# An expert layer behind an attention layer on one core: the first blocks' routing weights moved behind the last norm, and the second block list read two blocks later

## The diff under test

The first list's weights are computed in two parts. `share` now stands behind the last norm's `apply`, and `weigh` leaves the list of `route` events: its three operations stand in the run-in, behind the staging of block 2's weights. Block 1's weights are staged in the run-in too, ahead of block 1's rows. The second list is multiplied, read and finished in step 8 instead of step 6; PE's `list_late` gets a wait for the bias additions of blocks 0 to 7, since its output shares a PSUM bank with theirs. On POOL the waits for the stored `H` and the zeroed spare rows move from gather 4 to the first scatter, and gather 16 (the first that needs the second list) moves behind scatter 8.

```diff
@@ schedule()
-                    (14, "finish"), (14.2, "stage"), (14.3, "share"), (14.4, "weigh")):
+                    (14, "finish"), (14.2, "stage"), (19, "share")):
@@ PLACE: the events from o_transpose of the last sequence on move up by two, share goes to the last place
@@ POOL
                 pool.wait_ge(lists_ready, 1)
-                pool.wait_ge(h_stored, 16 * B)
-                pool.wait_ge(dump_in, 32)
                 for j in range(XRING, AHEAD):
                     gather(j)
                 for j in range(NBLK):
+                    if j + AHEAD < NBLK and j + AHEAD != EARLY:
+                        gather(j + AHEAD)
+                    if j == 0:
+                        pool.wait_ge(h_stored, 16 * B)
+                        pool.wait_ge(dump_in, 32)
+                    pool.wait_ge(y_weighted, j + 1)
+                    pool.indirect_dma_start(out, ..., Y[j % 2], None, compute_op=ALU.add)
                     if j + AHEAD == EARLY:
                         pool.wait_ge(tokens_ready, 2)
                         pool.wait_ge(lists_ready, 2)
                         pool.wait_ge(x2_stored, 32 * B)
-                    if j + AHEAD < NBLK:
                         gather(j + AHEAD)
-                    pool.wait_ge(y_weighted, j + 1)
-                    pool.indirect_dma_start(out, ..., Y[j % 2], None, compute_op=ALU.add)
@@ DVE, route events
                         elif part == "stage":
                             dve.wait_ge(w1_in, 16 * (E + 2))
                             stage(0, 0)
-                            stage(1, 1)
                         elif part == "share":
                             share(0)
-                        elif part == "weigh":
-                            for i in range(3):
-                                weight_tags(wtag[:, :, :, i, :], 0, i).then_inc(wtags_ready, 1)
@@ DVE, route_late and step
-                    elif j0 == 6:
+                    elif j0 == 8:
                         finish_late()
...
-                    if isinstance(j0, int) and j0 == 6:
+                    if isinstance(j0, int) and j0 == 8:
                         read_late()
@@ DVE, run-in
+                stage(1, 1)
                 take_tokens(1, 1)
                 stage(2, 0)
+                for i in range(3):
+                    weight_tags(wtag[:, :, :, i, :], 0, i).then_inc(wtags_ready, 1)
                 dve.wait_ge(late_gated, 1)
@@ PE, second_layer
-                    if isinstance(j, int) and j == 7:
+                    if isinstance(j, int) and j == 9:
                         pe.wait_ge(late_read, 1)
@@ PE, list_late
+                    pe.wait_ge(y_biased, 8)
                     pe.wait_ge(late_tagged, 5)
```

More of the change, by code:

```diff
@@ L266 @@
     ('o_transpose', 1): (
-        676, 698, 905, 908, 1036, 1039, 1142, 1143),
+        676, 698, 905, 908, 1036, 1039, 1140, 1141),
     ('proj_out',): (
-        707, 714, 912, 914, 1045, 1047, 1144, 1145),
+        707, 714, 912, 914, 1045, 1047, 1142, 1143),
     ('out_norm', 'stats'): (
-        717, 926, 1054, 1146),
+        717, 926, 1054, 1144),
     ('out_norm', 'moments'): (
-        729, 931, 1055, 1147),
+        729, 931, 1055, 1145),
     ('out_norm', 'rstd'): (
-        735, 932, 1062, 1149),
+        735, 932, 1062, 1147),
     ('out_norm', 'apply'): (
-        741, 939, 1073, 1150),
+        741, 939, 1073, 1148),
     ('gate_transpose',): (
@@ L282 @@
     ('route',): (
[L283 removed]
+        1088, 1092, 1106, 1117, 1118, 1120, 1125, 1129, 1131, 1132, 1134, 1135, 1136, 1137, 1139, 1146, 1149),
 }
@@ L724, in _ @@
                 for j in range(NBLK):
+                    if j + AHEAD < NBLK and j + AHEAD != EARLY:
[4 more added lines that the diff above has]
+                    pool.wait_ge(y_weighted, j + 1)
+                    pool.indirect_dma_start(out, bass.IndirectOffsetOnAxis(ap=slot_dest[:, j:j + 1], axis=0), Y[j % 2], None,
+                                            compute_op=ALU.add).then_inc(scattered[j % 2], 16)
                     if j + AHEAD == EARLY:
```

3 lines of the change are left out of this document (removed).

## What the kernel has to compute

```python
h = _L0_tok_ref(x, ...)
h = h + _L0_attn_ref(_layernorm(h), ...)
h = h + _L0_ffn_ref(_layernorm(h), ...)

def _L0_ffn_ref(x, gate_w, w1, b1, w2, b2):      # 2048 tokens x 192, 8 experts, 768 hidden
    logits = xf @ gate_w.T
    probs = softmax(logits)
    top_w, top_i = top_k(probs, 2)
    top_w = top_w / (sum(top_w) + 1e-09)
    ...                                          # every token goes to its two experts
    hidden = gelu(padded @ w1 + b1)
    out = hidden @ w2 + b2
    final[pt] += out[se, pos] * pw               # weighted, added back to the token
```

## Baseline

| | us |
|---|---|
| runs | 606.5, 608.1, 609.6 (median 608.1) |
| the profiled execution, its own time | 606.86 |
| its span, first to last instruction | 605.1 |
| PE (matmul) busy | 519.0 (86%) |
| DVE busy | 428.1 (71%) |
| ACT busy | 336.8 (56%) |
| POOL busy | 226.6 (37%) |
| chain that ended last | PE 61%, DVE 19%, issue 6%, POOL 5%, DMA 4%, ACT 3% |

### Its profile

How to read it: one execution, slowest core, us unless ns; L and a number is a source line. 1 busy time by engine, 2 the same in 40 slices (tenths; PEclk the granted TensorE clock), 3 DMA queues, 4 the chain that set the end, 5 groups by cost and what they waited for, 6 DMA issues and landing times.

```text
span 605.1 us, 11868 instructions
## 1 busy us (share of the span) xinstructions
PE 519.0 (86%) x3482; PEld 314.0 (52%) x3483; DVE 428.1 (71%) x927; ACT 336.8 (56%) x790; POOL 226.6 (37%) x282
## 2 busy tenths in 40 slices
PE   0558899995999999999997997459979999999991
PEld 0224223532334333444243333048979999999991
DVE  3579998894888999898679989984675344334420
ACT  1224676773788798788987877125342234423430
POOL 6892230423360233201422420022455565665542
PEclk9979999996999999999999999679998999999996
DMA  4282151129130338321313559287222333233321
GB/s 117 61 122 54 34 83 17 37 55 127 47 68 21 63 66 101 49 67 28 80 34 90 93 79 295 69 264 233 41 47 39 56 50 59 46 52 54 44 28 20
DMA packets 42252, 45.24 MB, mean 75 GB/s; under 512 B 10419, under 2 KB 37045, under 8 KB 42198
## 3 DMA queue, kind: packets, MB, share of 16 engines
q0 software_dynamic: 12864, 19.97, 19.4%
q1 hardware_dynamic: 29334, 24.62, 18.6%
HBM read 17.88 MB, written 7.70 MB: 42 GB/s over the span
## 4 chain that ended last, share of the span: by engine, by line
PE 61%; DVE 19%; issue 6%; POOL 5%; DMA 4%; ACT 3%; DVEq 1%; SPq 1%; POOLq 0%; ACTq 0%
PE psum L1390 11%; PE psum L1531 11%; PE psum L1508 8%; DVE MX L1188 6%; PE psum L1451 5%; PE psum L1458 5%; PE psum L1443 4%; PE psum L1515 4%; DVE arena L1202 3%; PE psum L1480 3%; POOL H L667 3%; PE psum L1427 2%; PE psum L1415 2%; ACT arena L825 2%; DMA arena<-MRM 1%
## 5 line engine op out<-in xcount | busy, mean ns | idle before, releaser
L825 ACT ACTIVATE arena<-psum 128x512 f32<-128x512 f32 x384 | 205.4, 616 | 50.5 <-PE psum L1451 28.2
L1188 DVE TENSOR_REDUCE MX<-psum 128x1 f32<-128x512 f32 x192 | 123.1, 680 | 21.2 <-PE psum L1443 20.6
L1202 DVE SCALAR_TENSOR_TENSOR arena<-arena 128x1024 f32<-128x1024 f32 x96 | 117.0, 1239 | 10.3 <-ACT arena L825 10.1
L1390 PE MATMUL psum<-arena 128*17 128x512 f32 x768 | 103.4, 611 | 11.9 <-DVE arena L1202 9.4
L732 POOL DMA_INDIRECT result<-T,slot_dest x39 | 65.4, 1677 | 65.7 <-DVE T L1318 64.5
L572 POOL DMA_DIRECT2D KS<-arena x72 | 36.9, 514 | 118.8 <-ACT arena L806 55.0
L1458 PE MATMUL psum<-KS,QS 96*128 96x512 bf16 x192 | 65.9, 385 | 1.1 <-ACT arena L825 0.9
L711 POOL DMA_INDIRECT xg_sb<-x_rows,slot_token x39 | 40.0, 1025 | 67.2 <-DVE slot_token L1123 38.1
L858 ACT ACTIVATE arena<-psum,b_sb 128x128 f32<-128x128 f32 x120 | 32.2, 397 | 55.5 <-PE psum L1515 55.5
L1443 PE MATMUL psum<-late_stacks,arena 96*128 96x512 bf16 x144 | 52.2, 403 | 8.9 <-DMA late_stacks<-arena 7.5
L1451 PE MATMUL psum<-arena,late_stacks 98*128 98x512 bf16 x144 | 52.6, 387 | 8.0 <-DMA arena<-MRM 6.5
(11 more groups left out here) (221 smaller groups left out, 743.8 us busy)
## 6 DMA issues: line engine op xcount, KB each, us to landing
late_stacks<-arena POOLq DMA_DIRECT2D x72, 64.0 KB, 3.7
QS<-arena SPq DMA_DIRECT2D x72, 64.0 KB, 3.6
KS<-arena POOLq DMA_DIRECT2D x72, 64.0 KB, 3.5
arena<-w SPq DMA_DIRECT2D x8, 576.0 KB, 9.6
arena<-arena SPq DMA_DIRECT2D x54, 64.0 KB, 3.8
arena<-w SPq DMA_DIRECT2D x8, 384.0 KB, 7.5
x_rows<-X SPq DMA_DIRECT2D x4, 384.0 KB, 4.0
result<-H SPq DMA_DIRECT2D x4, 384.0 KB, 4.6
```

Source lines behind the costliest of these rows:

```text
L825: act.activation((P1, P2)[ps][:, n % PRING, :], s, ACT.Exp, scale=(QSCALE, SIM_SCALE)[ps]).then_inc(done, 1)
L1188: dve.tensor_reduce(MX[:, g % 2, CT * i + c:CT * i + c + 1], slot(k), AX_X, ALU.max).then_inc(freed[k % RING], 1)
L1202: dve.scalar_tensor_tensor(p, p, 1.0, p, ALU.is_ge, ALU.mult).then_inc(masked, 1)
L1390: last = pe.matmul(acc[ps][32 * i:32 * i + VW, :], V[b][:, c, GH * (g % GB) + i, :], (P1, P2)[ps][:, n % PRING, :], start=c == 0, stop=c = ...
```

## Measured

New time over old: 0.9925, so faster.

The changed kernel takes 603.14 us in the median of 6 runs (601.99 to 603.88); the kernel before took 607.74 in 6 runs beside it (605.43 to 609.67). The ratio is 0.9925 [0.99, 0.995], about 4.6 us or 0.75%. So it is faster, by a little, as forecast (602.2, 599.8 to 605.0). The two terms behind the forecast came out unequally, and the profile says so: the profiled span went from 605.1 to 601.6, by 3.5 us, where the sum said 5.9.

A forecast was written before the change was run, and what follows sets the result against it. PE was taken to bound the expert layer, 8.71 us per two-block step. Entry −2.0 and steps 6 and 8 −3.9 sum to −5.9: profiled 606.86 becomes 601.0, median 602.2, range 599.8 to 605.0.

The forecast's parts named there:

- Term two: Steps 6 and 8: moving the second list to step 8 takes them from 24.27 to 20.4 us, −3.9 (−2.9 to −4.4).
- bound by PE: the second can start when its projection is there, 401.1: Entry: with `share` and tags gone from ahead, the additions to `H` wait only for PE and end at 401.7, not 404.76.
- It is just in time: Entry: DVE finishes block 1's weight copy and expert number at 410.2, for rows due at 410.4, with no margin.
- The term's near end, −1.6: Entry: the gain is only 1.6 us if block 1's copy is late by 0.4.
- The gather's landing: Entry: block 0's gathered rows land 6.8 us after issue, at 403.3, so the turning starts 2.0 us earlier than 405.29.
- The rival of quick gathers: Entry: block 0's rows land by 402, so the entry gains 3.0 us, sum −6.9, median 601.2; chance 0.15.
- What the entry's DMAs cost: nothing: Entry: gather 4 inside the stream of `w2` costs nothing; `w2` and `b2` land before PE and DVE ask for them.
- The clock did not fall again in step 6: Rival, step 6: PE's 1.3 us idle lowers the clock, losing 1.4 us; sum −4.5, median 603.6; chance 0.10.
- The wait did not come back in step 8: Rival, step 8: DVE is late and PE waits for the list, 3.5 us given back; median 605.7; chance 0.12.
- POOL did not hold the outputs back: Rival, step 12: gather 16 delays scatter 9, PE waits and loses a step of 8.71; median 610.9, slower; chance 0.03.
- The waits for eight bias additions and for `read_late`: Step 8: additions done by 458.6, asked at 460.8; reading done 464.7, asked at 464.8; the first costs nothing, the second fits.
- term one: Entry into the expert layer: earlier additions to `H` start block 0 earlier, −2.0 us (−1.6 to −3.0).

The follow-up runs named there:

- entry_only: The change's entry edits alone (`share`, weight tags and block 1's copy moved; second list and POOL as before), against the kernel before: 606.12 us, ratio 0.9979.
- after_fill: The changed kernel plus 42 useless transposes on PE in three idle places ahead of the last projections: 600.73 us, ratio 0.9924 to the kernel before.
- b2_first: The changed kernel with block 1's copy back ahead of the additions to `H` and `b2` loaded ahead of `w2`: 602.45 us, ratio 0.993 to the kernel before.
- best_fill: The changed kernel with the edits of b2_first and tags_later, gathers 4 to 7 held until `w2` lands, and 42 useless transposes: 599.37 us, ratio 0.9884.
- copy_back: The changed kernel with only block 1's weight copy put back ahead of the additions to `H`: 602.60 us, ratio 0.9925 to the kernel before.
- tags_later: The changed kernel with `share` and three weight tags of the second list moved into step 6, behind taking blocks 10 and 11: 602.61 us, ratio 0.9923.
- gather16_first: The changed kernel with gather 16 back ahead of scatter 8 on POOL: 605.01 us in one run.
- mid_only: The kernel before with only the second list, its reading and finish in step 8 and POOL's new order: 604.69 us, ratio 0.9954.
- before_fill: The kernel before plus 42 useless transposes in PE's idle time ahead of the last projections: 606.81 us, ratio 0.9999.

## Looking back

### Why the prediction came out, and where its steps failed

**Term two, −3.9, was right in mechanism and 0.34 too large: −3.56.** The wait of 1.3 in front of block 7's second layer came out as 1.37, with the releaser that was named. Step 6 is 1.63 longer than an ordinary one (10.34 − 8.71), where 1.3 + 0.2 was forecast, and step 8 1.66 (10.37 − 8.71), where the list's 1.5 was. The 0.20 lost in step 4 was not in the sum at all. The list itself took 1.88 (1.81 in the chain) at a clock of 1.00, 59 ns a matmul instead of 47: scaling the old 2.21 by the window's mean clock of 0.64 took too much of it for clock. The 0.2 that DVE's copies were to cost block 8 did not come; its first layer at 456.34 follows the second layer without idle time.

**The entry, −2.0 forecast, 0.0 in the pair of profiles, about −1.3 by entry_only's ratio.** The step that failed is "bound by PE: the second can start when its projection is there, 401.1". It took the projections' 2.85 us as a fixed length; in the profile after they took 5.21, and the second addition began at 403.39. They have two lengths, 2.85 and about 5, by the granted clock, and with the additions moved up they are what the entry waits for. after_fill, with 2.85, has block 2 2.9 us earlier than before, more than the −2.0 and near the far end of −3.0: its additions end at 6.18 behind the anchor, where the forecast 401.7 is 6.7, and its gather landed at 402.2, 7.9 behind it, where 403.3 is 8.3. The rest comes from the way from the turning to the first matmul, which the prediction kept at the old distance: 405.29 to 406.79 before, 1.50, and 402.18 to 403.11 in after_fill, 0.93.

**"It is just in time" for block 1's copy failed as well, by less.** The prediction gave the reading of the expert's number 0.3; the copy at 411.34 has 1.06 idle before it that no semaphore explains, and the first copy at the end of attention has the same in both kernels. The copy ended at 412.1, while block 1's rows were turned by about 411.3 (PE's last turning, of 0.27, began at 410.98). Cost at block 1: up to 0.65 at the lower clock (b2_first against after), some 0.3 at the higher (14.98 − 8.86 from block 0 in after_fill, 14.59 − 8.79 in best_fill). The term's near end, −1.6, did name this case, at 0.4.

**The gather's landing was right.** 6.8 us was taken for block 0's; the four of the entry landed after 6.5 to 6.8, and where nothing else was late the turning waited for it: 6.4 us behind the issue in copy_back and after_fill. The rival of quick gathers falls, and with it the estimate of 2.3 us from the fit of the Trainium skill, page "DMA: Bandwidth & Descriptors", section "Anatomy of one DMA — SWDGE (gpsimd) path", for a queue that shares the engines with 330 GB/s of other transfers; 2.8, as the later gathers have, is nearer to it.

**"What the entry's DMAs cost: nothing" held in the changed kernel and is conditional.** No wait for `w2` or `b2` shows. In copy_back, with block 2 at 20.75, both appear, and all but 0.1 of the 2.6 is lost again by step 6. In after_fill, equally early, they don't: there SP begins the loads of `w2` at 392.94, 1.31 ahead of the anchor; in copy_back it begins at 395.12, with the anchor. The loads wait for the last normalising transposes, and these and the last sum over V ahead of them run at the higher clock in after_fill too (0.66 and 1.05 us, against 1.08 and 1.91 in copy_back).

**The other rivals.** The clock did not fall again in step 6 (1.00). The wait did not come back in step 8; tags_later shows how near it is. POOL did not hold the outputs back: scatter 9 was issued at 473.22, about where it was put, and gather16_first prices a longer hold at 0.33. The waits for eight bias additions and for `read_late` cost nothing, as said.

**Why the median was only 0.9 off though the profile's sum was 2.4 off.** In part this is luck. The drop between the medians was 4.6, where 5.9 was forecast, so 1.3 off, and 0.4 of that is hidden because the median before came out at 607.74 with more runs and not at the 608.1 that the forecast started from. As for the profiles: of the 2.4, 2.0 is term one and 0.34 term two. The two profiles are a pairing unkind to the change: that of before lost little to the clock up to step 6 (51.21), while other profiles with its entry lost more (53.98 in mid_only, 54.81 in before_fill); that of after has the projections at the lower level. Over many executions the entry's edit alone gave 1.3 us by entry_only's ratio, in between. How often each case comes isn't shown, since only profiles show the stretch and no kernel has two.

### What to carry to other kernels

Before an operation's length is used as the new bound of a stretch, look at the granted clock of that stretch: work that used to hide behind another engine's queue has its clock on the path once that queue is cleared. An edit that wins time at an entry makes every transfer behind it less covered; look for the next landing before counting the gain, and move that transfer first. Where PE has idle time that nothing can use, a few useless matmuls in it can be worth more than the edit they follow, but here only where they stood close to the work that matters: with 28 of them some 11 us ahead the projections kept their 4.98 us, with 42 in three places, the last two just ahead, they took 2.85 on the changed entry (3.25 on the one before).

### What was not expected of the hardware

The same 16 matmuls of 97x128 by 97x192 in float32 take 2.85 us at a granted clock of 1.00 and 4.90 to 5.21 at 0.50, and which it is changes between kernels whose code up to there is the same on PE (copy_back 2.85, tags_later 5.03). DVE's copies that take their source from a register have up to 1.06 us of idle time ahead of them that no semaphore explains (411.34 in after), and at other times none (412.35), though the same register loads stand ahead of both; what decides it isn't shown. The eight loads of `w2` keep SP's queue for 11.3 to 13.6 us. Where that ends late, as in copy_back at 408.73, the stores and `b2` follow at once behind it, at 408.78 to 413.30, and so move with its start.

What stays open: the 0.20 us in step 4, and why the projections' clock differs between profiles whose code on PE is the same.
